# Each expert's first 32 tokens by running lists of the largest keys, in place of a scan, counting passes and a round trip through DRAM

## The edit

The selection becomes a key: in the place of a chosen expert stands 2048 less the number of the token, elsewhere zero. As each chunk's keys are there, TensorE turns them to 64 experts by 512 tokens, ScalarE copies them behind the list of the 32 largest keys found so far, and VectorE takes the 32 largest of the 544 anew: four maxima of eight with three replacements between them. Three of the four chunks are placed in steps 7 to 10 of the cross-attention. After the fourth, four small matmuls put the list into the layout of the slots, and one operation makes tokens of keys. The writes of rows, the load of the iota and the loads of weights are issued in another order.

```diff
+    c["first_key"] = (NT - token_order().reshape(NP, P).T).astype(np.float32)
+    e, j, n = np.arange(P)[:, None, None], np.arange(4)[None, :, None], np.arange(16)[None, None, :]
+    c["pick"] = (e == 4 * n + j).reshape(P, 64).astype(np.float32)
...
+        found8 = [pv(i * (CAP + CW), CAP + CW)[0:E0] for i in range(2)]
...
 # TensorE, attention
+                    if L == "x0" and "moe" in SEQ:
+                        for c in {7: (0, 1), 9: (2,)}.get(e, ()):
+                            turn_keys(c)
...
+            def turn_keys(c):
+                pe.wait_ge(S("moe.sel"), c + 1)
+                o = take(pe, "one", ("moe.kT", c), "moe.keys", c + 1)
+                for i in range(G):
+                    last = nc.tensor.transpose(o[0:E0, i * P:i * P + P], rep[:, c * G + i, :], cst["ident"])
+                last.then_inc(S("moe.kT_psum"), 1)
...
 # TensorE, moe
-                pe.wait_ge(S("moe.sel"), NC)
-                o = take(pe, "big", "moe.selT", "moe.cum", 1)
-                ob = o[:].bitcast(BF16).rearrange("p (b n t) -> p b n t", b=2, t=T)
-                for p in range(NP):
-                    for b2 in range(2):
-                        r = slice(T * b2, T * b2 + T)
-                        last = nc.tensor.transpose(ob[:, b2, p, :], sel[r, p].rearrange("p b e -> p (b e)"), identb[r, r])
-                last.then_inc(S("moe.selT_psum"), 1)
-
-                pe.wait_ge(S("moe.tokr"), 16)
-                o = take(pe, "one", "moe.tokT", "moe.toks", 1)
-                nc.tensor.transpose(o[:, 0:16], tokr, cst["ident"][0:16, 0:16]).then_inc(S("moe.tokT_psum"), 1)
+                turn_keys(NC - 1)
+                pe.wait_ge(S("moe.listed"), NC)
+                o = take(pe, "one", "moe.tok", "moe.toks", 1)
+                for j in range(4):
+                    last = mm(o[32 * j:32 * j + 32, 0:16], found8[0][:, 0:CAP], cst["pick"][0:E0, 16 * j:16 * j + 16],
+                              start=True, stop=True, skip_group_check=True)
+                last.then_inc(S("moe.tok_psum"), 1)
...
 # VectorE, start_stage
                     choose_experts(ch)
-                    if ch >= 2:
-                        expert_weights(ch - 2)
...
 # VectorE, attention, ahead of the next chunk's choice
+                    if L == "x0" and "moe" in SEQ:
+                        if e == 7:
+                            dve.wait_ge(S("x.m_psum"), NP * XORD["x0"] + 12)
+                            link(v.memset(found8[0][:, 0:CAP], 0.0))
+                            first_tokens(0)
+                        elif e == 8:
+                            expert_weights(0)
+                            first_tokens(1)
+                        elif e == 9:
+                            expert_weights(1)
+                        elif e == 10:
+                            first_tokens(2)
+                            expert_weights(2)
...
 # VectorE, choose_experts
-                link(v.tensor_tensor(ex0[:, t, :], lg[:, t, :], m8[:, t, 0:1].to_broadcast([P, G, E0]), ALU.subtract))
-                v.tensor_scalar(sel[:, t, 0, :], rep[:, t, :], MARK, None, ALU.is_equal)
-                v.tensor_scalar(sel[:, t, 1, :], rep[:, t, :], MARK, None, ALU.is_equal).then_inc(S("moe.sel"), 1)
+                link(last)
+                v.scalar_tensor_tensor(out=rep[:, t, :], in0=rep[:, t, :], scalar=MARK, in1=cst["first_key"][:, t].unsqueeze(2).to_broadcast([P, G, E0]),
+                                       op0=ALU.is_equal, op1=ALU.mult).then_inc(S("moe.sel"), 1)
+                v.tensor_tensor(ex0[:, t, :], lg[:, t, :], m8[:, t, 0:1].to_broadcast([P, G, E0]), ALU.subtract).then_inc(S("moe.less"), 1)
+
+            def first_tokens(c):
+                old, new = found8[c % 2], found8[(c + 1) % 2]
+                dve.wait_ge(S("moe.keys"), c + 1)
+                for i in range(0, CAP, 8):
+                    last = v.max(new[:, i:i + 8], old)
+                    if i + 8 < CAP:
+                        link(last)
+                        link(v.match_replace(old, new[:, i:i + 8], old, 0.0))
+                last.then_inc(S("moe.listed"), 1)
+                dve.wait_ge(S("moe.listed"), c + 1)
...
 # VectorE, expert_weights: the 0/1 selection is now "key > 0", in the same operation as the product
-                link(v.tensor_tensor(wn[:, t], ex0[:, t], sel[:, t, 0, :], ALU.mult))
+                link(v.scalar_tensor_tensor(out=wn[:, t], in0=rep[:, t], scalar=0.0, in1=ex0[:, t], op0=ALU.is_gt, op1=ALU.mult))
...
 # VectorE, moe
-                expert_weights(NC - 2)
-                dve.wait_ge(S("moe.selT_psum"), 1)
-                v.tensor_tensor_scan(cum, slot_of["moe.selT"][:].bitcast(BF16), zcol[:].to_broadcast([P, NT]), 0.0, ALU.add, ALU.add)\
-                    .then_inc(S("moe.cum"), 1)
-                dve.wait_ge(S("moe.cum"), 1)
-
-                for i in range(COUNTS):
-                    link(v.tensor_scalar(junk[0], cum, cst["slot_no"][:, i:i + 1], None, ALU.is_le, ALU.add, accum_out=tokc[:, i:i + 1]))
-                dve.wait_ge(S("moe.count"), 1)
-                v.tensor_scalar(tokc[:, COUNTS:], tokc[:, COUNTS:], 0.5, NT / 2, ALU.mult, ALU.add).then_inc(S("moe.tokc"), 1)
                 expert_weights(NC - 1)
-                dve.wait_ge(S("moe.tokT_psum"), 1)
-                v.tensor_copy(toks, slot_of["moe.tokT"][:, 0:16]).then_inc(S("moe.toks"), 1)
+                first_tokens(NC - 1)
+                dve.wait_ge(S("moe.tok_psum"), 1)
+                v.tensor_scalar(toks, slot_of["moe.tok"][:, 0:16], -1.0, float(NT), ALU.mult, ALU.add).then_inc(S("moe.toks"), 1)
                 dve.wait_ge(S("moe.toks"), 1)
                 v.tensor_scalar(toki, toks, float(NT - 1), None, ALU.min).then_inc(S("moe.toki"), 1)
...
 # ScalarE: the start_stage call of exp_logits goes
+            def keys_in(c):
+                act.wait_ge(S("moe.kT_psum"), c + 1)
+                if c >= 2:
+                    act.wait_ge(S("moe.listed"), c - 1)
+                else:
+                    act.wait_ge(S("x.m_psum"), NP * XORD["x0"] + 12)
+                a(found8[c % 2][:, CAP:], slot_of["moe.kT", c][0:E0, :], ACT.Copy).then_inc(S("moe.keys"), 1)
...
+                    if L == "x0" and "moe" in SEQ:
+                        if e == 7:
+                            exp_logits(0)
+                            keys_in(0)
+                            keys_in(1)
+                        elif e == 8:
+                            exp_logits(1)
+                        elif e == 9:
+                            exp_logits(2)
+                            keys_in(2)
...
 # ScalarE, moe: its six counting passes go
                 exp_logits(NC - 1)
+                keys_in(NC - 1)
...
 # SyncE, moe
-                sp.wait_ge(S("ln.x_ready"), LN0["x0"] + NP // 2)
-                sp.wait_ge(S("attn.pv_done"), NP * ORD["x0"] + NP)
-                load("iota", iota16, d["iota16"])
-                load("moe_upb", w0b, d["w_gu0"][:, EW:])
...
+                write_rows(0, NC - 1)
+                write_rows(NC - 1, NC)
+                sp.wait_ge(S("attn.pv_done"), NP * ORD["x0"] + NP)
+                load("iota", iota16, d["iota16"])
                 write_weights(0, NC - 1)
-
+                write_weights(NC - 1, NC)
+                load("moe_upb", w0b, d["w_gu0"][:, EW:])
+                sp.wait_ge(S("moe.tok_psum"), 1)
                 sp.dma_start(wd0[0:I0], d["w_down0"]).then_inc(S("ld_moe_down"), 16)
-                sp.wait_ge(S("moe.tokc"), 1)
-                sp.dma_start(tokd.rearrange("(e b i) -> b e i", b=2, i=CAP // 2), tokc).then_inc(S("moe.tokd"), 16)
-                sp.wait_ge(S("moe.tokd"), 16)
-                sp.dma_start(tokr, tokd.rearrange("(n p) -> n p", p=P)).then_inc(S("moe.tokr"), 16)
-                write_weights(NC - 1, NC)
```

More of the change, by code:

```diff
@@ L24 @@
 EW = 46
-COUNTS = 10
 E1, I1 = 8, 352
@@ L60, with token_order @@
 ROUTED_AT = [n for n in range(NTILE) if n not in SHARED_AT]
-ROWS_WRITTEN = 6 * 16
+ROWS_WRITTEN = 8 * 16
+def token_order():
+    p, b2, t = np.meshgrid(np.arange(NP), np.arange(2), np.arange(T), indexing="ij")
+    return (b2 * NP * T + p * T + t).reshape(-1)
 def constants():
@@ L81, in constants @@
     c["first_row"] = np.repeat((np.arange(P) % T == 0).astype(np.float32)[:, None], T, 1)
-    half = np.arange(P)[:, None] // E0
-    c["slot_no"] = (half * (CAP // 2) + np.arange(CAP // 2)[None, :]).astype(np.float32)
-    c["slot_no_half"] = c["slot_no"] + 0.5
+    c["first_key"] = (NT - token_order().reshape(NP, P).T).astype(np.float32)
+    e, j, n = np.arange(P)[:, None, None], np.arange(4)[None, :, None], np.arange(16)[None, None, :]
+    c["pick"] = (e == 4 * n + j).reshape(P, 64).astype(np.float32)
     own = np.zeros((P, 4), np.float32)
@@ L112 @@
 }
-def token_order():
-    p, b2, t = np.meshgrid(np.arange(NP), np.arange(2), np.arange(T), indexing="ij")
-    return (b2 * NP * T + p * T + t).reshape(-1)
 def build(nc, d, out, upto=6):
@@ L223, in build @@
```

(24 more changed lines are left out.)

## The computation

```python
NUM_EXPERTS, TOP_K, HIDDEN, INTER, CAPACITY = 64, 8, 128, 96, 32
logits = x @ gate_w.T
topk_p, topk_i = top_k(softmax(logits), TOP_K)
topk_p = topk_p / sum(topk_p)
flat_e = topk_i.reshape(-1)                       # in the order of the tokens
pos = cumsum(one_hot(flat_e), axis=0) - 1, taken at flat_e
dispatch[flat_e, pos] = x_rep                     # pos >= CAPACITY is dropped
y = (silu(dispatch @ w_gate) * (dispatch @ w_up)) @ w_down
out = sum over the token's 8 experts of y[flat_e, pos] * topk_p * (pos < CAPACITY)
```

## The kernel as it stood

| what | us |
|---|---|
| three runs | 648.82, 649.01, 646.09 (median 648.82) |
| the profiled execution: its own time, its span | 648.39, 646.6 |
| VectorE busy in 120 to 130, 130 to 140, 140 to 150, 150 to 160 | 7.80, 5.85, 3.80, 9.74 |
| TensorE busy in the same stretches | 8.91, 6.67, 2.65, 1.03 |
| granted clock of TensorE in the same stretches | 1.00, 0.97, 0.50, 0.50 |
| choice of experts of the last chunk (L1051 to L1060) | 147.51 to 150.34 |
| weights of two chunks (L1066 to L1069, twice) | 150.26 to 153.25 |
| ln sum, statistics of two tiles (L862 to L868) | 133.53 to 134.76 |
| reciprocal and product of `normalise` (L985, L986) | 134.68 to 135.45 |
| the 16 gathers (L1736) | first start 188.07, last start 209.41, last landing 212.09 |
| load of `in_w_down`, 3072 KB, issue to landing | 17.9 |
| load of the rest of `in_w_gu`, 1728 KB, issue to landing | 9.1 |

### Profiler output for the unedited kernel

One profiled execution on the slowest core, in us unless ns is written; L12 is line 12 of the kernel. 1 busy time (PEld: TensorE's weight loads), 2 busy tenths in 40 slices (PEclk: granted clock), 3 DMA queues, 4 the chain that ended last, 5 costly groups with the idle time before them and its releaser, 6 DMA issues.

```text
span 646.6 us, 12782 instructions
## 1 busy us (share of the span) xinstructions
PE 473.4 (73%) x4956; PEld 309.4 (48%) x4956; DVE 407.2 (63%) x1083; ACT 284.2 (44%) x546; POOL 262.9 (41%) x312
## 2 busy tenths in 40 slices
PE   4967899841004799959787888975659999888962
PEld 1653444531002598834444334534537887666620
DVE  2776445648952677245655556765789877888712
ACT  1245666522600413703563466751473455555413
POOL 4424143140037202021735832176570277767722
PEclk9979999985555899979989899996668999999987
DMA  8990000009502000060000000011103122431041
GB/s 316 403 344 2 4 3 3 3 3 307 119 20 78 10 2 3 2 276 3 1 2 3 2 3 3 3 36 34 34 29 121 40 83 96 131 119 62 37 152 65
DMA packets 20271, 47.77 MB, mean 74 GB/s; under 512 B 5378, under 2 KB 9362, under 8 KB 19346
## 3 DMA queue, kind: packets, MB, share of 16 engines
q1 hardware_dynamic: 16626, 39.56, 18.3%
q0 software_dynamic: 3584, 7.38, 3.4%
HBM read 30.65 MB, written 16.15 MB: 72 GB/s over the span
## 4 chain that ended last, share of the span: by engine, by line
PE 51%; DVE 20%; issue 8%; ACT 7%; POOL 7%; DMA 4%; SPq 1%; POOLq 0%; ACTq 0%; DVEq 0%
PE big L756 12%; PE one L736 7%; PE one L756 5%; PE big L572 4%; ACT pool L1400 4%; DVE pool L1160 3%; PE big L553 3%; PE one L589 3%; POOL pool L1736 3%; DVE PT L977 2%; POOL xd L1698 2%; PE one L490 2%; DMA rows<-in_rows 1%; PE one L616 1%; PE big L834 1%
## 5 line engine op out<-in xcount | busy, mean ns | idle before, releaser
L756 PE MATMUL big<-poolr 128*128 128x512 f32 (+1 forms) x216 | 74.3, 427 | 18.3 <-issue 12.1
L1643 POOL TENSOR_SCALAR veps<-mv 128x2 f32<-128x2 f32 (+1 forms) x36 | 8.7, 241 | 193.7 <-DVE mv L868 182.2
L1708 POOL DMA_INDIRECT y<-qs,few x56 | 61.7, 1103 | 17.1 <-issue 14.9
L970 DVE TENSOR_REDUCE mx<-big 128x16 f32<-128x1024 f32 x32 | 39.0, 1223 | 46.3 <-PE big L553 46.2
L1400 ACT ACTIVATE pool<-qs,constants 128x512 f32<-128x512 f32 x96 | 61.0, 709 | 6.3 <-DVE qs L943 6.3
L1587 ACT ACTIVATE pool<-big 128x512 f32<-128x512 f32 (+1 forms) x54 | 32.2, 599 | 63.9 <-PE big L756 63.9
L572 PE MATMUL big<-pool 64*64 64x512 f32 x384 | 51.2, 607 | 8.3 <-ACT pool L1400 4.8
L1662 POOL TENSOR_SCALAR pool<-pool,constants 128x512 f32<-128x512 f32 x64 | 43.0, 691 | 29.3 <-PE big L553 28.7
L756 PEld LDWEIGHTS big<-poolr 128*128 128x128 f32 (+1 forms) x216 | 39.8, 193 | 30.9 <-issue 14.7
L1262 DVE TENSOR_TENSOR pool<-pool,big 128x512 f32<-128x512 f32 (+1 forms) x54 | 36.8, 682 | 16.3 <-ACT pool L1587 16.3
L1698 POOL DMA_INDIRECT xd<-rl,few x32 | 36.3, 1134 | 26.4 <-DVE rl L1126 14.8
(11 more groups left out here) (252 smaller groups left out, 1088.1 us busy)
## 6 DMA issues: line engine op xcount, KB each, us to landing
xd<-rl SPq DMA_DIRECT2D x1, 7540.0 KB, 35.7
w<-in_w_gu SPq DMA_DIRECT2D x1, 4416.0 KB, 20.2
PT<-xd SPq DMA_DIRECT2D x14, 260.0 KB, 3.0
pool<-in_w_down SPq DMA_DIRECT2D x1, 3072.0 KB, 17.9
w<-in_w_gu SPq DMA_DIRECT2D x1, 2816.0 KB, 10.1
vbd<-in_w_gu SPq DMA_DIRECT2D x7, 352.0 KB, 3.1
vbd<-y SPq DMA_DIRECT2D x4, 512.0 KB, 5.3
vbd<-in_w_gu SPq DMA_DIRECT2D x1, 1728.0 KB, 9.1
```

Of the source, the lines that this page charges most:

```text
L756: last = mm(o, weights[a_], data[b_], start=start and i == 0, stop=stop and i == len(PASSES) - 1)
L970: v.tensor_reduce(mx[:, r % 2, :], slot_of[L, "m", r][:].rearrange("p (h k) -> p h k", h=H), X, ALU.max)\
L1708: g_.indirect_dma_start(out=y2, out_offset=bass.IndirectOffsetOnAxis(ap=dest[:, k, i:i + 1], axis=0), in_=yb[k % 2][:, i, :], in_offset=No ...
```

## Measured

Faster: a run takes 2.4% less time than it did.

| | before | after |
|---|---|---|
| median of four runs, us | 648.91 (646.09 to 649.48) | 632.44 (631.77 to 633.19) |
| the profiled execution: its time, its span | 648.39, 646.6 | 632.38, 630.5 |
| first gather starts | 188.07 | 171.64 |
| last gather starts | 209.41 | 190.78 |
| last group of gathered rows is turned on TensorE | 212.23 | 197.15 |

The ratio of the times is 0.9755, with a 95% interval from 0.9725 to 0.9785: 16.5 us by the medians, and as much (646.6 less 630.5 is 16.1) in the two spans.

What follows compares the result with a forecast made beforehand. VectorE's chain was taken to bound the gathers' start: 134.8 + 38 = 173 us instead of 188, 15 sooner. One us was left for contention, yet the gain put at 15: 634 us, from 627 to 641.

Steps and rivals of the forecast that it cites:

- The strongest way to slower: VectorE's wide list passes cost 1.4 us, not 0.72; 28 add 19 us: 653 us; slower by over 0.5% had 0.03.

## Review

### Why the prediction was right

**The main cause.** Scan and counting passes held VectorE from 153.26 to 181.5 us with the gathers waiting for them. In their place come four lists of 5.45 us, 22 us, and the first can start at 134, before the last chunk is normed. The kernel before with scan and counting kept, but matmuls in place of the DRAM trip and the last chunk's weights written ahead of the counting, took 644.29 us, which is 4.3 of the 16.5 us. With four lists in place of scan and counting, all of them behind the last choice of experts, it took 635.26 us, another 9.0 less. The remaining 2.8 us come from making three of the lists early, and that is little, for VectorE's work stays the same 37 us and only its idle time shrinks. That each pass is paid in full was measured too: with each pass of the three early lists done twice the kernel took 649.63 us, 17 us more for 16 us of passes.

**The price of a pass.** Forecast 0.72 us over 544 columns, from 0.21 at 64 and the slope of a copy; measured 0.70 to 0.72, and 5.45 us for a list where 5.5 was said. The Trainium skill, "VectorE: DVE Perf Modes", in the section on the TRN2 errata, gives (N + 151)/0.96 ns for an fp32 sum of two tensors; for 544 columns that is an estimate of 724 ns, and the trace agrees, though this is a maximum and not a sum. (At 64 columns the same estimate is 224 ns, and the trace has 0.21 us.) The strongest way to slower, 1.4 us a pass, did not come about.

**The gathers' start.** Forecast: the first list near 134.8, VectorE busy nearly without a break, gathers at 173 instead of 188. Measured: 133.96, two breaks of half a microsecond, 171.64, so 16.4 us sooner than the 188.07 before. The sum of lists, weightings, choices and norms on one engine was the right model.

**What rides behind.** Forecast: 16 gathers and what follows only shift, with 1 us for the down weights loaded beside them. This step was wrong twice, and it is luck that the two errors nearly cancel. The first gather took 3.53 us before and 1.31 after, so the last one starts 18.6 us sooner and not 16.4. Then the load of 3072 KB held the rows back: 9.4 us from issue to landing in the median where it was 2.6 before, the first group on TensorE only at 189.78 although its gathers had started by 175.77. At the turning of the last group 15.1 us of the 18.6 are left (212.23 to 197.15), so contention cost 3.5 us and not 1. That it was this load is shown: with the load moved to about 120 us the gathers landed in 2.6 us, and the last group was turned 3.9 us sooner, of which 0.5 was there before the first gather. Of the forecast it holds that the load landed (near 189 us) before the last gather started (190.78); that was no protection. The Trainium skill, "DMA: Bandwidth & Descriptors", in the section on queues, rings and completion order, says that each DMA engine takes turns packet by packet between the queues that have work. The trace agrees: from 180 to 187 us the engines moved 44 packets of the load and 43 of the gathers, one for one, but 1.38 MB for 0.06. The first gather landed 15.3 us after its issue, near 187 us, and so none before the load was nearly done.

**The size.** Forecast 634 us with 627 to 641; measured 632.44. The forecast's own terms give 14 us, 15 by the earlier start less 1 for contention, but it put the gain at 15. Measured, the gathers start 16.4 us sooner; 2.2 are gained at the first gather and 3.5 lost to the load. Another 0.7 is gained on the way to the expert sums, which begin 14.37 us after the last group is turned and not 15.07. That makes 15.8 us there (227.30 to 211.52) and 16.1 in the spans.

**What stays open.** Why the first gather took 3.53 us in the kernel before. In every other kernel here it took 1.31; in all of these the last rows were in DRAM some time before, and in the kernel before the gather waited for that very write. It wasn't isolated.

### What to carry to other kernels

When work replaces a serial chain on one engine, add up everything that this engine does from the first new instruction to the end of the chain: an "early" place hides only the time in which the engine would have been idle, here 2 to 3 of 22 us. A load issued just as small gathers begin is paid by the first consumer of the gathers, even if it lands before the last of them. And what is won by removing a wait in front of TensorE can be lost again in its clock, here some 2 of 3.9 us: look at the granted clock where the last piece arrives before pricing it.

### What the runs showed of the hardware

- A maximum of eight and a replacement of eight take 0.72 and 0.70 us over 64 x 544 f32, and 0.21 us over 128 x 64.
- Beside a load of 3072 KB the engines moved one packet of the gathers (some 1.5 KB) for one of the load (31 KB). The 16 gathers took 9.4 us to land in the median (15.5 at most), alone 2.6 (3.1 at most), while GpSimd issued them at the same 1.25 us each: the issue shows nothing of it.
- With the last group's rows there 3.9 us sooner the expert sums started only 1.8 us sooner, and the medians differ by 1.5 (630.89 for 632.44 us, not clear of noise): the clock fell to 1.2 GHz just behind the start of the last group, whose 26 matmuls took 2.46 us. With the late heap of work it was back at 2.4 GHz by then, and they took 1.33 us.
